# Six row buffers for the expert blocks, adds ordered only where the expert changes, and written-out step orders for both steady bodies

## The edit

The rows of a block get six buffers and `yrows` three. The single semaphore `added` becomes three, one for each `yrows` buffer, and a block's add waits for the add one (and two) before only if that block belongs to another expert, or if the block lies past the last one in use; what it has to wait for is computed in `make_table` and read from the table into a register on GpSimd. SyncE loads the rows of a block one block ahead of its weights. The first six numbered blocks are written out ahead of the loop. The count of rows is multiplied out inside the last pass and `make_table` runs there, ahead of that pass's end; the seven tails are stored as soon as their places are known. The order of the steps in both steady bodies (`BESIDE`) is no longer computed but written out, and `ALONE` and `BESIDE_LAST` are filtered from it.

```diff
-ROUND, RING = 6, 3
+ROUND, RING, ROW_RING, Y_RING = 6, 3, 6, 3
...
+    for layer in range(2):
+        for back in range(1, 3):
+            for b in range(BLOCKS):
+
+                r = (b - back) % Y_RING
+                rounds = layer * len(range(r, BLOCKS, Y_RING)) + len(range(r, max(b - back + 1, 0), Y_RING))
+                c[0, B_PAST + (2 * layer + back - 1) * BLOCKS + b] = ADDED + 64 * rounds
...
-    def landed(self, n):
-
-        full = len(range(self.k % RING, BLOCKS, RING)) * self.layer
-        return self.turn * (16 * n) + 16 * n * (full + 1)
+    def landed(self, ring, n):
+
+        full = len(range(self.k % ring, BLOCKS, ring)) * self.layer
+        turn = self.i * (ROUND // ring) + self.k // ring
+        return turn * (16 * n) + 16 * n * (full + 1)
...
+STEADY = {
+    "A": {
+        "pe": """
+            u.scores.4 u.scores.5 u.mix.0 u.scores.6 u.scores.7 u.probs.4 u.scores.8 u.scores.9 u.probs.5 u.probs.6
+            ...
+def steady(kind, steps):
+
+    out = {}
+    for e in FLOW:
+        told = [(("euh".index(s[0])), s.split(".")[1], int(s.split(".")[2])) for s in STEADY[kind][e].split()]
+        out[e] = [s for s in told if s in steps]
+    return out
+
+
+def steps_of(kind, experts, units, head):
+    return {(g,) + s for g, steps in enumerate((experts, units, head)) for s in steps}
+
+
 FIRST = {k: order(k, [], steps_units(k, False, True), steps_head(k)) for k in "AB"}
-ALONE = {k: order(k, [], steps_units(k, True, True), steps_head(k)) for k in "AB"}
-BESIDE = {k: order(k, steps_experts() + (steps_parts() if k == "A" else []), steps_units(k, True, True), steps_head(k)) for k in "AB"}
-BESIDE_LAST = {k: order(k, steps_experts(), steps_units(k, True, False), []) for k in "AB"}
+ALONE = {k: steady(k, steps_of(k, [], steps_units(k, True, True), steps_head(k))) for k in "AB"}
+BESIDE = {k: steady(k, steps_of(k, steps_experts() + steps_parts(), steps_units(k, True, True), steps_head(k))) for k in "AB"}
+BESIDE_LAST = {k: steady(k, steps_of(k, steps_experts(), steps_units(k, True, False), [])) for k in "AB"}
...
-    table = sb("table", [1, 2, BLOCKS], I32)
+    table = sb("table", [1, 4, BLOCKS], I32)
...
-    rows = [sb(f"rows{k}", [P, TOK, ROW]) for k in range(3)]
+    rows = [sb(f"rows{k}", [P, TOK, ROW]) for k in range(ROW_RING)]
...
-    yrows = [sb(f"yrows{k}", [P, TOK, D]) for k in range(2)]
+    yrows = [sb(f"yrows{k}", [P, TOK, D]) for k in range(Y_RING)]
...
+    def wait_added(eng, b, back):
+
+        if not (isinstance(b.g, int) and b.g < back * Y_RING):
+            eng.wait_ge(added[b.k % Y_RING], b.landed(Y_RING, 4) + (ADDED - 64 * back))
+
+    def all_added(eng, layers):
+        for r in range(Y_RING):
+            eng.wait_ge(added[r], ADDED + 64 * layers * len(range(r, BLOCKS, Y_RING)))
+
     def blocks(engine, kind, run):
 
-        run(Block(kind, 0, 0))
-        with engine.Fori(0, (BLOCKS - 2) // ROUND) as i:
+        for k in range(1 + ROUND):
+            run(Block(kind, 0, k))
+        with engine.Fori(1, (BLOCKS - 2) // ROUND) as i:
             for k in range(1, 1 + ROUND):
                 run(Block(kind, i, k))
         run(Block(kind, (BLOCKS - 2) // ROUND, 1))
...
-                sp.wait_ge(table_ready, layer + 1)
-                sp.wait_ge(scattered, CLEARED + (layer + 1) * PASSES * 16 * 2 * TOK)
-                sp.wait_ge(part_stored, 16 + 16 * 2 * ROUTED)
+                sp.wait_ge(tails_ready, layer + 1)
                 for e in range(ROUTED):
                     at_row = sp.value_load(tails[0:1, e:e + 1], min_val=0, max_val=ROUTED * REGION - BLOCK)
                     sp.dma_start(regions[bass.ds(at_row, BLOCK), :].rearrange("(p t) d -> p t d", t=TOK), tail[:, :, :]
                                  ).then_inc(tail_landed, 16)
                 sp.wait_ge(tail_landed, 16 * ROUTED * (layer + 1))
-
-                def fetch(b):
-                    r = b.k % 3
-                    sp.wait_ge(x_turned, b.count(1, -2))
-                    sp.wait_ge(y_out, b.count(1, -2))
-                    if not (b.opens and b.layer == 0):
-                        sp.wait_ge(added, b.g * 64 + (ADDED - 128))
-                    e = sp.value_load(table[0:1, 0, bass.ds(b.number, 1)], min_val=0, max_val=ROUTED - 1)
+                sp.wait_ge(table_ready, layer + 1)
+                sp.wait_ge(scattered, CLEARED + (layer + 1) * PASSES * 16 * 2 * TOK)
+                sp.wait_ge(part_stored, 16 + 16 * 2 * ROUTED)
+
+                def fetch_rows(b):
+
+                    r = b.k % ROW_RING
+                    wait_added(sp, b, ROW_RING // Y_RING)
+                    alone(sp)
+                    sp.wait_ge(x_turned, b.count(1, 1 - ROW_RING))
+                    sp.wait_ge(y_out, b.count(1, 1 - ROW_RING))
+                    alone(sp)
                     row = sp.value_load(table[0:1, 1, bass.ds(b.number, 1)], min_val=0, max_val=ROUTED * REGION)
                     sp.dma_start(rows[r][:, :, :], regions[bass.ds(row, BLOCK), :].rearrange("(p t) d -> p t d", t=TOK)
                                  ).then_inc(row_landed[r], 16)
+
+                def fetch_weights(b):
+                    r = b.k % RING
                     sp.wait_ge(b_down, b.count(NT, -2 * NT))
+                    alone(sp)
+                    e = sp.value_load(table[0:1, 0, bass.ds(b.number, 1)], min_val=0, max_val=ROUTED - 1)
                     sp.dma_start(wb[r][:, :, :, :].rearrange("p u s c -> p u (s c)").bitcast(F32),
                                  w_parts[bass.ds(e * 2, 2), :, :].rearrange("u p c -> p u c")).then_inc(w_landed[r], 16)
                     sp.dma_start(wdb[r][:, :, :].rearrange("p n h -> p (n h)"),
                                  wd[bass.ds(e, 1), :, :, :].rearrange("a p n h -> (a p) (n h)")).then_inc(w_landed[r], 16)
 
+                def fetch(b):
+                    if b.opens:
+                        fetch_rows(b)
+                    if not b.last:
+                        fetch_rows(b.next())
+                    fetch_weights(b)
+
                 blocks(sp, kind, fetch)
...
             def add(b):
                 pool.wait_ge(y_out, b.count(1, 1))
-                pool.wait_ge(added, b.g * 64 + ADDED)
                 alone(pool)
+
+                for back in range(1, 3):
+                    past_it = pool.value_load(table[0:1, 1 + back, bass.ds(b.number, 1)], min_val=ADDED,
+                                              max_val=ADDED + 64 * 2 * BLOCKS)
+                    pool.wait_ge(added[(b.k - back) % Y_RING], past_it)
+                    alone(pool)
                 dram = x2 if b.layer == 0 else out
                 for t in range(TOK):
                     pool.indirect_dma_start(
-                        out=dram, out_offset=bass.IndirectOffsetOnAxis(ap=rows[b.k % RING][:, t, D + 1:D + 2].bitcast(I32), axis=0),
-                        in_=yrows[b.k % 2][:, t, :], in_offset=None, compute_op=ALU.add).then_inc(added, 16)
+                        out=dram, out_offset=bass.IndirectOffsetOnAxis(ap=rows[b.k % ROW_RING][:, t, D + 1:D + 2].bitcast(I32), axis=0),
+                        in_=yrows[b.k % Y_RING][:, t, :], in_offset=None, compute_op=ALU.add).then_inc(added[b.k % Y_RING], 16)
...
                 elif step == "end":
+                    if isinstance(p.i, int) and p.i == PASSES - 1:
+                        make_table("AB".index(p.kind))
...
             def make_table(layer):
                 dve.wait_ge(counted, layer + 1)
-                count_afresh()
-                then(dve.tensor_copy(found[:, :], bank["Y"][0:1, 0:8]))
+                then(dve.tensor_copy(found[:, :], bank["S0"][0:1, 0:8]))
+                dve.tensor_tensor(tails[:, :], found[:, :], bcst[:, B_BASE:B_BASE + 8], ALU.add).then_inc(tails_ready, 1)
...
+                then(dve.scalar_tensor_tensor(out=gone_by[:, :], in0=expert[:, 0, :], scalar=float(ROUTED), in1=gone_by[:, :],
+                                              op0=ALU.is_lt, op1=ALU.mult))
+                then(dve.scalar_tensor_tensor(out=begins[:, 0, :], in0=expert[:, 0, :], scalar=float(ROUTED),
+                                              in1=bcst[:, B_NUMBER:B_NUMBER + BLOCKS], op0=ALU.is_ge, op1=ALU.mult))
+                then(dve.tensor_tensor(gone_by[:, :], gone_by[:, :], begins[:, 0, :], ALU.add))
+                for back in range(1, 3):
+
+                    lo = B_PAST + (2 * layer + back - 1) * BLOCKS
+                    number = bcst[:, B_NUMBER:B_NUMBER + BLOCKS]
+                    then(dve.scalar_tensor_tensor(out=begins[:, 0, :], in0=gone_by[:, :], scalar=float(back - 1), in1=number,
+                                                  op0=ALU.add, op1=ALU.is_lt))
+                    then(dve.scalar_tensor_tensor(out=begins[:, 0, :], in0=begins[:, 0, :], scalar=-64.0,
+                                                  in1=bcst[:, lo:lo + BLOCKS], op0=ALU.mult, op1=ALU.add))
+                    then(dve.tensor_copy(table[:, 1 + back, :], begins[:, 0, :]))
```

(116 more changed lines are left out.)

8 lines of the change are left out of this document (2 added, 6 removed).

## The computation

```python
x = L0_attn_a_hidden_states                                   # (32, 256, 128)
x = x + _L0_attn_a_ref(_layernorm(x), Wq, bq, Wk, bk, Wv, bv, rel_bias)   # 16 heads over 256 positions
x = x + _L0_ffn_ref(_layernorm(x), sg, su, sd, rg, ru, rd, wr, rb)
x = x + _L0_attn_b_ref(_layernorm(x), qkv_proj, qkv_bias, out_proj, out_bias)  # attends over the 32
x = x + _L0_ffn_ref(_layernorm(x), sg, su, sd, rg, ru, rd, wr, rb)

def _L0_ffn_ref(x, sg, su, sd, rg, ru, rd, wr, rb):           # H, I, E_ROUTED, TOP_K = 128, 352, 7, 2
    def _expert(h, g, u, d):
        return jnp.einsum('...i,hi->...h', jax.nn.silu(h @ g.T) * (h @ u.T), d)
    probs = jax.nn.softmax(x @ wr.T + rb, axis=-1)
    scores, idx = jax.lax.top_k(probs, TOP_K)
    scores = scores / scores.sum(axis=-1, keepdims=True)
    w = jnp.sum(scores[..., None] * jax.nn.one_hot(idx, E_ROUTED, dtype=x.dtype), axis=-2)
    out = _expert(x, sg, su, sd)
    for e in range(E_ROUTED):
        out = out + w[..., e:e + 1] * _expert(x, rg[e], ru[e], rd[e])
    return out
```

## Where the time went without the edit

| | before |
|---|---|
| median of 3 runs | 3372.57 us |
| the profiled execution: its time / its span | 3374.18 us / 3372.3 us |
| PE busy | 2170.9 us, 64% |
| VectorE (DVE) busy | 1532.8 us, 45% |
| ScalarE (ACT) busy | 1118.8 us, 33% |
| GpSimd (POOL) busy | 1144.6 us, 34% |
| queue q1 (loads and stores), share of 16 engines | 14.2% |
| queue q0 (indirect), share of 16 engines | 8.5% |

### One profiled run, no edit

One profiled execution on the slowest core, in us unless ns is written; L12 is line 12 of the kernel. 1 busy time (PEld: TensorE's weight loads), 2 busy tenths in 40 slices (PEclk: granted clock), 3 DMA queues, 4 the chain that ended last, 5 costly groups with the idle time before them and its releaser, 6 DMA issues. The chain is left out here.

```text
span 3372.3 us, 63613 instructions
## 1 busy us (share of the span) xinstructions
PE 2170.9 (64%) x20228; PEld 1476.1 (44%) x20228; DVE 1532.8 (45%) x5470; ACT 1118.8 (33%) x2285; POOL 1144.6 (34%) x1939
## 2 busy tenths in 40 slices
PE   6889899899894544444444577777774444444444
PEld 3566566566563333333332455555553323332332
DVE  3767677677673222222222455555553222222222
ACT  4767677677671111111111222222221111111111
POOL 2242332342422222233224344444442333232223
PEclk8979888888886777777777666667667776777777
DMA  3221211212212333333333000000002333333333
GB/s 97 58 67 46 79 52 48 77 52 55 78 35 84 69 69 69 69 69 69 69 68 59 16 23 24 25 25 25 25 23 85 70 69 69 69 69 69 68 69 58
DMA packets 164751, 195.42 MB, mean 58 GB/s; under 512 B 24737, under 2 KB 111010, under 8 KB 164626
## 3 DMA queue, kind: packets, MB, share of 16 engines
q1 hardware_dynamic: 94610, 147.95, 14.2%
q0 software_dynamic: 52352, 37.79, 8.5%
q10 hardware_dynamic: 17664, 8.39, 0.9%
HBM read 105.53 MB, written 54.95 MB: 48 GB/s over the span
## 5 line engine op out<-in xcount | busy, mean ns | idle before, releaser
L1341 PE MATMUL bank_E<-cst,rows 128*128 128x128 f32 x304 | 83.6, 430 | 797.5 <-DMA rows<-regions 797.5
L948 ACT ACTIVATE z<-z,nm 128x256 f32<-128x256 f32 x1024 | 441.4, 501 | 134.5 <-DVE nm L1114 133.9
L1114 DVE CUSTOM_DVE_ANT_0 z<-bank_S,big 128x256 f32<-128x256 f32 x1024 | 377.2, 420 | 143.5 <-PE bank_S L1381 84.9
L1280 DVE TENSOR_TENSOR xbl<-bank_E,xbh 128x512 fp32r<-128x512 f32 x76 | 52.5, 691 | 823.2 <-ACT xbh L997 823.2
L877 POOL DMA_INDIRECT out_x<-yrows,rows x152 | 237.6, 1563 | 554.8 <-DVE yrows L1299 437.4
L877 POOL DMA_INDIRECT x<-yrows,rows x152 | 236.0, 1552 | 555.0 <-DVE yrows L1299 436.4
L1341 PEld LDWEIGHTS bank_E<-cst,rows 128*128 128x128 f32 x304 | 54.3, 215 | 829.4 <-DMA rows<-regions 828.5
L856 POOL DMA_INDIRECT regions<-xs,index x256 | 249.2, 974 | 300.2 <-DVE index L1225 166.9
L1390 PE MATMUL bank_T<-cst,z 128*128 128x128 f32 x2048 | 340.5, 309 | 13.2 <-ACT z L948 5.0
L997 ACT ACTIVATE xbh<-bank_E 128x512 fp32r<-128x512 f32 x76 | 45.4, 597 | 893.6 <-PE bank_E L1341 893.6
L1390 PEld LDWEIGHTS bank_T<-cst,z 128*128 128x128 f32 x2048 | 263.4, 158 | 86.6 <-issue 36.4
(11 more groups left out here) (179 smaller groups left out, 4309.4 us busy)
## 6 DMA issues: line engine op xcount, KB each, us to landing
wb<-w_parts SPq DMA_DIRECT2D x76, 704.0 KB, 4.2
rows<-regions SPq DMA_DIRECT2D x76, 260.0 KB, 2.7
wdb<-in_wd SPq DMA_DIRECT2D x76, 192.0 KB, 4.2
qx<-qk_hi SPq DMA_DIRECT2D x128, 64.0 KB, 2.1
kx<-qk_hi SPq DMA_DIRECT2D x128, 64.0 KB, 2.1
kx<-qk_lo SPq DMA_DIRECT2D x128, 64.0 KB, 2.1
qx<-qk_lo SPq DMA_DIRECT2D x128, 64.0 KB, 2.1
w_parts<-part SPq DMA_DIRECT2D x14, 352.0 KB, 2.3
```

Source lines behind the costliest of these rows:

```text
L948: last = act.activation(zt, zt, ACT.Exp, bias=nm[:, n % NM_RING, t:t + 1], scale=-1.0)
L1114: last = dve.tensor_tensor_reduce(z[:, n % Z_RING, t * SEQ:(t + 1) * SEQ], bank[s][:, t * SEQ:(t + 1) * SEQ], bias_a[:, h, P - P * t:P - P ...
L1341: last = pe.transpose(bank[name][:, t * P:(t + 1) * P], source[:, t, 0:D], ident)
```

## A guess before measuring

The prediction took the row-buffer ring to bound the expert blocks, and engines at 10.5 us a block once it opened. Terms: 3372 - 821 (blocks) + 50 (landing waits) = 2601; predicted 2600 us, range 2500 to 2730.

## Timing with the edit

New time over old: 0.7154, so faster.

The changed kernel takes 2410.65 us (median of 8 runs, 2399.2 to 2420.36) where the one before takes 3368.97 us (median of 8 runs): a ratio of 0.7154, 95% interval 0.7136 to 0.7172. The forecast was 2600 us, 2500 to 2730, so the kernel became faster than the range allowed.

A forecast was written before the change was run, and what follows sets the result against it.

The forecast's parts named there:

- right ring: Expert blocks: PE's 797.5 us wait for rows ends a ring through yrows, adds, landing and fetch; six buffers open it.
- a block too long: 76 blocks of routed experts: 10.5 us a block after the change, 76 x (21.3 - 10.5) = 821 us less.
- a stage left at zero: Passes and table: written-out orders and the table built earlier put at -20 to +20 us together; no row shown prices them.
- POOL at 9 to 10 us a block: Expert blocks: 7.1 us for four adds, 1.7 us from yrows to the first, plus two unpriced register reads.
- PE at 8.5 to 9.5: Expert blocks: PE needs 9.9 us at granted clock 0.78, partly spent waking after idle, so perhaps 8.5 to 9.5.
- the three loads: Expert blocks: PE, POOL and the DMA engines (6.2 us), this close, disturb each other, so 10.5 us a block.
- The waits for a landing: Expert changes and blocks past the last, about 8 times a layer: an add waits 3.2 us, 50 us given back.
- The start of the sum: Expert blocks before the change: 21.3 us a block, from which 10.5 was subtracted for 76 blocks.
- the sum: Whole kernel: 3372 - 821 + 50 = 2601 us, from the blocks' gain and the waits given back.

## Afterwards

### Why the prediction was wrong: right ring, a block too long, and a stage left at zero

**The main cause.** The kernel became 958 us faster mainly because six buffers of rows opened the ring that had set the period of a block (fetch of the rows, products, result, four adds, their landing, next fetch into the same buffer): a fetch no longer waits for the add of three blocks before. The two stages of 38 blocks, one in each half (A and B), went from 1561 to 700 us together. With three buffers of rows put back, the rows loaded together with their block's weights again and all else kept, the kernel took 3351.8 us and a block 21.4 us, against 20.5 us before and 9.2 us after. This part of the prediction, that the wait for rows was the end of a ring and would go away, was right.

**What bounds a block then: right candidates, wrong size.** The prediction took POOL at 9 to 10 us a block, PE at 8.5 to 9.5, and 10.5 us for a block because the three loads would disturb each other, plus 50 us in all where an add waits for a landing: 771 us of gain. Measured was 861 us. Four terms were off, not all to the same side:

- POOL was put at 9 to 10 us a block: 7.1 us for four adds, 1.7 us from the result to the first add, and two register reads. In the trace of after, the next block's first add follows the last one of the block before by the same 0.30 us as any other, so a block costs POOL 4 x 1.86 = 7.44 us. The 1.7 us and the reads were latencies of a POOL that stood idle; once results wait for POOL, they hide behind the adds. The first add comes 26.1 us after the first fetch, and from there POOL's adds and gaps fill the stage of A: 26.1 + 282.7 + 41.6 = 350.4 us. When two of four adds per block were cut from 128 to 32 rows, the stage fell by 21.5 us for 16.8 us less of POOL's work.
- PE needs 7.61 us a block where nothing holds it, not 8.5 to 9.5. The slowdown of the three loads by each other was small, although the DMA engines' share rose from 0.32 to 0.71: PE waited 38 us for weights in both stages together, 0.5 us a block. PE's clock was higher with the idle gone: granted 0.93 of full speed in the block stage where it was 0.73 (means between its two levels, 1.2 and 2.4 GHz; with the 0.73 PE stood idle for half of the stage, 10.9 us at a time), and its busy time for the same instructions fell from 377 to 301 us.
- The waits for a landing were too cheap. They were put at 3.2 us each and 50 us in all; nine gaps in the blocks of A and eight in those of B, up to 6.9 us long, cost 41.6 and 37.7 us, 79 us together. The landings became longer (median 3.8 us from issue in A and 4.5 us in B, where it was 3.3 us in both). When every add waits for the one before, so that fewer are under way, the gap is 4.0 us and the median landing 3.3 us again.
- The start of the sum was too high: it counted 21.3 us for a block, where the two stages before took 1561 us, 20.5 us a block. That overstated the gain by 58 us.

So the sum stood at 76 x 10.5 + 50 = 848 us for both stages after the change, 148 us above the 700 measured: 177 us too much for the blocks (10.5 us where they take 8.2 without the waits) and 29 us too little for the waits. The 58 us at the start hid part of this, by luck, and left 90 us.

The Trainium skill, in "Perfetto Trace Analysis", section "DMA Instruction — SWDGE (GPSIMD)", states that the profiled end of such a DMA is the end of generating descriptors and not of moving data. The trace agrees: 1.55 us on POOL, medians of 3.3 to 4.5 us to the landing. That is how the same four adds are 7.44 us to the engine and 3 x 1.86 + 3.3 = 8.9 us, or more, to whoever waits for the last to land.

**The waits that were taken away.** Of the 861 us that the blocks gained, the buffers, with the rows loaded one block ahead, bring 662: with six buffers and every add still ordered the blocks took 899 us, 11.8 us each, and the kernel 2609.9 us. Ordering only where the expert changes brings the other 198 us, by removing a gap of 4.0 us in front of most blocks' adds, and without the buffers it brings nothing. The order at a change of expert has to stay: the Trainium skill, in "DMA: Bandwidth & Descriptors", section "Rules for kernel authors", states that another write that lands between an accumulating DMA's read and its write of the same bytes is lost. No run here shows that; in this kernel only blocks of different experts add to the same token.

**The step that failed outright.** The prediction put the written-out orders of the passes and the earlier table of blocks at -20 to +20 us together, with the words that no row shown prices them. They made -101 us: -121 in the passes of B, -22 in the gaps, +42 in the passes of A. With the orders computed as before and the rest of the change kept, the kernel took 2487.6 us, the passes of B 723.8 us and those of A 893.1 us, against 716.3 and 893.5 before the change, while the gap between passes and blocks stayed at 5 us. So the orders did both passes and the earlier table and tails the gaps, and a stage of 716 us in which PE was busy for 503 was treated as if it had nothing to give.

**What the order did in the passes of B.** A pass of B is a chain through one pass into the next: kept tokens, norm, the shared expert's gates and down product, the mixes (probabilities times values), output of attention, kept tokens. Before, two of the four copies of the probabilities stood behind the ranking on DVE, and all four mixes stood behind the down product on PE, each waiting for DVE in turn: 13.4 us from down to the turned context. In the new order three mixes run between the gates, and it is 6.8 us. With only the mixes moved back, and the tail of ACT in the order this needs, the passes of B took 696.8 us (+101.8) and the kernel 2508.4 us. The front of the pass, from the kept tokens to the first gate, also became shorter, 14.6 to 12.3 us; with three of its steps put back in the old order it was 15.6 us, and the passes of B took 658.6 us (+63.6). The two effects overlap: together they are more than the 121 us gained.

**What the order did in the passes of A.** It costs 42 us: in all six kernels profiled with it those passes take 927 to 940 us, in the two with computed orders 893 us. PE is busy 842 us there instead of 787 for the same instructions at nearly the same clock (0.84 and 0.85). Most of the 54 us lies in the score products (queries times keys), which use 32 of TensorE's 128 rows each: the same 888 of them keep PE busy 219.7 us instead of 173.5, and 173.6 with the orders computed again. Four in a row, from two steps of the order, take no longer than two. Here is a group of four before the change and one of two after it, each while the granted clock was 1.00 (2.4 GHz):

```profile
501.06 0.50 PE L1381 MATMUL bank_S<-kx,qx 32*128 32x256 f32 x4
```

```profile
522.97 0.50 PE L1514 MATMUL bank_S<-kx,qx 32*128 32x256 f32 x2
```

The computed order issues 28 of a pass's 32 score steps in pairs, the written-out one 12. That this makes up the 42 us was not tried by pairing the steps in the written-out order.

**What stays open.** Why the landings became longer was not isolated; with every add ordered, or with three buffers, they are short again, but both also spread the loads out (share of the DMA engines 0.54 and 0.31, against 0.71). Nor were the buffers tried without the loading of rows one block ahead.

### What to carry to other kernels

When a buffer ring sets the period and opens, price the next limit by the engines' back-to-back times for the work, not by the latencies seen while they stood idle: 7.44 us on POOL and 7.61 on PE here, where idle latencies made it 9 to 10 and 8.5 to 9.5. Take the length of a stage before from its own ends, not from a rounder window: 0.8 us too much for a block was 58 us of false gain. A relaxed ordering is worth something only once the ring is open: nothing with three buffers, 198 us with six. And if a change reorders steps in a stage whose engines are all partly idle, compare the two orders along the chain that leads into the next turn; putting the stages at zero because no row prices them cost this forecast about as much (101 us) as the blocks did (90 us).

### What the runs showed of the hardware

- An accumulating indirect DMA of 128 rows of 512 bytes takes POOL 1.55 to 1.56 us, one of 32 rows 1.33 us, both with 0.30 us between them: a quarter of the rows saves 0.23 us. Most of the cost does not depend on the rows.
- The indirect DMA that scatters 128 rows to the regions in the passes, without accumulation, takes POOL 0.97 us (median), where the accumulating one takes 1.55.
- Two register reads per block on POOL left no trace in the gap of 0.30 us while adds were queued.
- The DMA engines moved 157 GB/s at a share of 0.71 in the block stage, and the two loads of weights slowed only from 4.2 us each to 4.8 and 5.3 us.
- Score products that use 32 of TensorE's 128 rows overlap when two steps of two products follow each other: four take 0.50 us, and two alone take 0.50 us as well.
